# A four-stage megakernel on one core: fewer sends ahead of a root, a later repair gather, and expert rows added by transfers

## Chip, cores and metric

One NeuronCore of a Trainium2 chip. The metric is the device time of one execution in microseconds; lower is better. A profiled execution gives the trace.

## What is computed

The input is `x` of 4096 tokens by 128 channels. Four blocks follow one another, each of the form `x = x + f(layernorm(x))`:

```python
x = x + attn_a(_layernorm(x))   # cos, cumulative product over 8, layer norm, small FFN (16 -> 512 -> 128), layer norm
x = x + ffn(_layernorm(x))      # mixture of 8 experts, top 2
x = x + attn_b(_layernorm(x))   # linear attention, 16 heads, cos/sin features
x = x + ffn(_layernorm(x))      # the same experts again

def ffn(x):                     # 4096 tokens, 8192 (token, slot) pairs
    topk_vals, topk_idx = jax.lax.top_k(xf @ Wr.T, 2)
    w = jax.nn.softmax(topk_vals)
    sort_idx = jnp.argsort(topk_idx.reshape(-1))          # pairs in the order of their experts
    chunks = xf[sort_idx // 2].reshape(8, 1024, 128)      # equal pieces, whatever the counts
    h = jax.nn.gelu(jnp.einsum('ecd,edf->ecf', chunks, W1), approximate=False)
    eo = jnp.einsum('ecf,efd->ecd', h, W2).reshape(8192, 128)
    return zeros.at[sort_idx // 2].add(eo * w_sorted[:, None])
```

All inputs and outputs are fp32.

## The kernel before

**Layout.** `x_all` keeps all 4096 tokens in SBUF, as 8 groups of 512 tokens (`GT` = 4 tiles of 128). Each engine has its own instruction stream, written out by hand; semaphores join them. The order in the code is the order on each engine.

**Block 1** (`first_block`, one per engine) is a software pipeline over iterations g = -1 to 8. `head` works on group g+1, `tail` on group g, `late` on group g-1. POOL computes the roots `rstd_x`, `rstd_a`, `rstd_s`, `rstd_n` of the layer norms (L507, each with a shift at L508) and sends each normalised token row twice, once for each of its two slots, into the buckets of `xs_dram` in HBM by an indirect DMA of 128 rows (`write_rows`, L489): eight sends for each group. `send(g - 2, 0, EARLY)` stands ahead of the roots `a`, `s` and `x`, the rest behind them. DVE chooses the two experts of a token in 12 parts (`choose_next`), spread between its other work, and turns ranks into slots. Iteration 7 has `tail` and no `head`; iteration 8 only `late`, after which group 7 is sent.

**Route tables** (`find_buckets`, DVE): where in `xs_dram` each 512-token quad of the sorted order lies. A quad that crosses two buckets is repaired: 32 rows are gathered (L553, `fix_rows`), stored by SP (L400) behind the buckets and read from there. `gather_all` has a column per quad, four for single rows of the first quad and one for the repair.

**Experts** (`experts(run)`, run 0 and 1): 16 turns of 512 rows. POOL gathers rows (L553 to L558, L541), PE transposes them (L1441), DVE splits them into two fp32r parts (L818, L819), PE multiplies with W1 in three products for each of four chunks (L1446 to L1448), ACT applies Gelu (L685), PE multiplies with W2 (L1455), DVE weighs the rows (L1179), and POOL scatters them to `y_dram` by four indirect DMAs (L546).

**Attention** (`attention_step`, steps b = -1 to 10): `head` begins group b+1, `feat` makes features of group b, `tail` and `late` finish groups b-1 and b-2. A step's DVE stream begins with the roots' statistics of the `late` group, then `kvm` (L1305), `nrm` (L1311) and, per unit of features, `round_` (L1259), `less` (L1265) and `absolute` (L823). Between them DVE adds the two expert rows of group b+1 into `x_all` (`add_expert`, L1279) from `y_in`, which SP loads from `y_dram` (L418), and takes statistics of the sum (L1231). ACT makes sines (L717, L719) and one exponential (L726); each change between them loads a table of 1.28 us. POOL computes `rstd_a` for the late group (w = "t", L586), the product `vk` (L603) and its copy (L607), `rstd_x` for the head group (w = "h", L586), and sends the rows of group b-3 (L489).

The wait that sets POOL's order for these, in `attention_step`:

```python
                if head:
                    inverse_root_of("h", b.plus(1))
                if sent >= 0:
                    for s in range(SLOTS):
                        send_group(sent, s)
```

## Time and profile before

| what | value |
|---|---|
| median of 3 runs | 716.25 us (714.25 to 717.8) |
| profiled execution | 718.17 us, its span 716.4 us |
| mean granted TensorE clock | 0.898 |
| PE busy | 540.7 us |
| DVE busy | 460.2 us |
| POOL busy | 381.0 us |
| ACT busy | 361.7 us |
| chain that ended last | PE 46%, DVE 22%, POOL 12%, issue 9%, ACT 7%, DMA 3% |

The span begins with the first instruction and ends with the last; the execution's time has 1.8 us around it. The stages lie in it as follows: block 1 to about 187 us, the first experts' start at 190 and their end at 318, attention to 566, the second experts to 698, the last adds and stores to 716.

### The profile page before, as it was taken

What the parts mean: (1) busy time and instruction counts of PE and PEld (TensorE: products, weight loads), DVE (VectorE), ACT (ScalarE), POOL (GpSimd) and SP (SyncE); (2) the same over time, 40 slices, a digit from 0 to 9 for tenths busy, and PEclk for the clock granted to TensorE, in tenths of its full rate; (3) what the DMA queues carried; (4) which work ended last, traced back from release to release, by engine and by line L of the source; (5) the groups of instructions that cost most, each with busy time, mean ns of one, the idle gap of its engine ahead of it and who ended that gap; (6) DMA issues with size and microseconds to landing.
All of it is one profiled execution on the core that took longest, in us unless ns stands there. A gap on an engine that the chain in (4) does not pass through costs nothing.

```text
span 716.4 us, 11265 instructions
## 1 busy us (share of the span) xinstructions
PE 540.7 (75%) x3688; PEld 398.6 (56%) x3698; DVE 460.2 (64%) x1679; ACT 361.7 (50%) x584; POOL 381.0 (53%) x483
## 2 busy tenths in 40 slices
PE   1768888874389999935789888988853289999940
PEld 1335444442179999924545564656523169999940
DVE  7879888855234545525799999999834425445415
ACT  2556666641045455414888788778722025546510
POOL 5214777777627777640122155456554627777650
PEclk9979999995689999976899999999975589999985
DMA  6993100011114334331001011000010113433319
GB/s 201 421 425 156 35 32 31 31 36 45 47 54 130 115 112 122 107 111 37 30 31 31 2 60 45 17 31 28 27 39 26 43 54 101 140 114 101 101 42 346
DMA packets 33632, 65.54 MB, mean 91 GB/s; under 512 B 7593, under 2 KB 17073, under 8 KB 31537
## 3 DMA queue, kind: packets, MB, share of 16 engines
q1 hardware_dynamic: 22672, 39.22, 15.4%
q0 software_dynamic: 10912, 25.74, 11.5%
q8 instruction: 23, 0.38, 0.2%
q14 instruction: 25, 0.20, 0.1%
HBM read 28.45 MB, written 36.49 MB: 91 GB/s over the span
## 4 chain that ended last, share of the span: by engine, by line
PE 46%; DVE 22%; POOL 12%; issue 9%; ACT 7%; DMA 3%; SPq 0%; POOLq 0%; DVEq 0%
PE TB L1455 18%; POOL xs_dram L489 7%; PE F L1446 4%; PE F L1448 4%; PE F L1447 4%; PE TA L1441 3%; DVE pair L1265 2%; PE TA L1678 2%; PE F L1621 2%; ACT sm L631 1%; PE TB L1711 1%; DVE x_all L1279 1%; PE TA L1648 1%; POOL rstd_a L507 1%; DVE x_all L1295 1%
## 5 line engine op out<-in xcount | busy, mean ns | idle before, releaser
L546 POOL DMA_INDIRECT y_dram<-pair,scatter_idx x128 | 125.2, 978 | 59.8 <-issue 38.7
L1455 PE MATMUL TB<-ew,hid 128*128 128x128 f32 x1024 | 119.6, 275 | 0.0
L1455 PEld LDWEIGHTS TB<-ew,hid 128*128 128x128 f32 x1024 | 117.0, 192 | 0.4 <-ACT hid L685 0.4
L685 ACT ACTIVATE hid<-F 128x1024 f32<-128x1024 f32 x64 | 65.7, 1027 | 89.3 <-PE F L1448 89.3
L818 DVE CAST xt_part<-TA 128x512 fp32r<-128x512 f32 x32 | 22.1, 692 | 106.3 <-PE TA L1441 106.3
L489 POOL DMA_INDIRECT xs_dram<-features,slot_idx x64 | 65.5, 1023 | 22.4 <-issue 22.4
L489 POOL DMA_INDIRECT xs_dram<-row_buf,slot_idx x64 | 63.7, 996 | 20.9 <-issue 20.9
L1446 PE MATMUL F<-xt_part,ew_part 128*128 128x512 f32 x128 | 55.0, 429 | 3.0 <-DVE xt_part L819 3.0
L1448 PE MATMUL F<-xt_part,ew_part 128*128 128x512 f32 x128 | 52.3, 408 | 0.0
L1447 PE MATMUL F<-xt_part,ew_part 128*128 128x512 f32 x128 | 51.7, 404 | 0.0
L1493 PE MATMUL F<-w1k,identb 128*128 128x512 bf16 x171 | 45.0, 402 | 0.8 <-issue 0.3
L1259 DVE TENSOR_SCALAR pair<-F 128x1024 f32<-128x1024 f32 x32 | 38.8, 1214 | 9.2 <-PE F L1621 7.9
L1179 DVE TENSOR_TENSOR pair<-TB,weight 128x512 f32<-128x512 f32 x32 | 22.1, 691 | 35.0 <-PE TB L1455 34.3
L541 POOL DMA_INDIRECT pair<-xs_dram,gather_idx x28 | 27.2, 972 | 27.8 <-DVE gather_idx L1163 20.5
L1678 PE MATMUL TA<-features,pair 128*32 128x256 f32 x512 | 32.6, 411 | 12.3 <-issue 7.0
L1265 DVE TENSOR_TENSOR pair<-F,pair 128x1024 f32<-128x1024 f32 x32 | 38.8, 1211 | 0.2
L603 POOL TENSOR_TENSOR pair<-hid,order_key 128x512 f32<-128x512 f32 x8 | 11.7, 1458 | 48.7 <-ACT order_key L726 48.7
L682 ACT ACTIVATE half_tanh<-meta 128x4 f32<-128x4 f32 x32 | 6.7, 209 | 59.9 <-DVE meta L1161 59.7
L719 ACT ACTIVATE features<-pair,half_pi 128x1024 f32<-128x1024 f32 x32 | 36.5, 1141 | 0.1
L717 ACT ACTIVATE features<-pair 128x1024 f32<-128x1024 f32 x32 | 33.8, 1057 | 4.3 <-DVE pair L1265 4.2
L1621 PE MATMUL F<-ew_part,xt_part 128*128 128x512 f32 x96 | 28.8, 429 | 7.8 <-ACT xt_part L695 5.5
L1455 PE MATMUL TB<-w2t,hid 128*128 128x128 f32 x256 | 30.7, 278 | 3.8 <-ACT hid L649 3.8
(314 smaller groups left out, 1279.6 us busy)
## 6 DMA issues: line engine op xcount, KB each, us to landing
xs_dram<-features SPq DMA_DIRECT2D x16, 1056.0 KB, 24.2
ew<-in_L_ffn_W SPq DMA_DIRECT2D x32, 256.0 KB, 3.1
y_in<-y_dram SPq DMA_DIRECT2D x16, 256.0 KB, 2.9
features<-y_dram SPq DMA_DIRECT2D x16, 256.0 KB, 5.5
x_all<-in_L_attn_a_x SPq DMA_DIRECT2D x8, 256.0 KB, 5.8
y_dram<-pair,scatter_idx POOLq DMA_INDIRECT x128, 2.2
out_dram<-x_all SPq DMA_DIRECT2D x8, 256.0 KB, 5.8
xs_dram<-features,slot_idx POOLq DMA_INDIRECT x64
```

The lines of the kernel that those rows point to most:

```text
L489: g.indirect_dma_start(xs_dram[:, :], bass.IndirectOffsetOnAxis(idx[:, k:k + 1], 0), row, None).then_inc(signal, 16)
L546: g.indirect_dma_start(y_dram[:, :], bass.IndirectOffsetOnAxis(scatter_idx[s][:, t:t + 1], 0), expert_out[s][:, t, :], None).then_inc(scat ...
L685: a(hid[s][:, 2 * half:2 * half + 2, :], F[:, 2 * half:2 * half + 2, :], ACT.Gelu).then_inc(eh_ready, 1)
L1259: return MARK(v.tensor_scalar(dst, src, ROUND, ROUND, ALU.add, ALU.subtract))
L1265: v.tensor_tensor(dst, src, dst, ALU.subtract).then_inc(S["ang"], 1)
L1446: mm(dst, w[0], x[0], start=True, stop=False)
L1447: mm(dst, w[1], x[0], start=False, stop=False)
L1448: return mm(dst, w[0], x[1], start=False, stop=True)
L1455: ins = mm(dst[:, t * P:(t + 1) * P], hidden(c, t), w(c), start=(t == 0 and c == 0 and not onto), stop=(t == GT - 1 and c == 3))
L1493: mm(F[:, 0, :], identb[:, :], w1k[:, :], start=True, stop=True)
L1621: ins = mm(F[:, c, :], rows_in[:, chunk], wkf_part[w_part][:, :], **flags)
L1678: ins = mm(H_A[j * VW:(j + 1) * VW, a * 2 * P:(a + 1) * 2 * P].rearrange("p (s c) -> p s c", s=2), vk[b.q][:, a, t, j * VW:(j + 1) * VW], ...
```

## The change

1. In block 1 `EARLY` goes from 3 to 2, and in iteration 7 it is 6. In iteration 7 DVE does ten of the twelve choice parts ahead of the wait for `zs`, where four stood.
2. In the experts the eight single-row gathers of sets 0 and 1 come first, and the repair gather behind them; set 1 no longer reads a quad, so the wait for the repaired store moves to the third turn. `gather_all` grows by four columns.
3. In attention the expert rows of groups 1 to 7 are added into `x_all` by accumulating DMAs that POOL issues (`add_rows`), slot 0 three groups ahead, slot 1 two groups ahead and behind a wait for slot 0. DVE waits for slot 1 ahead of its statistics. Group 0 stays with `y_in` and DVE.
4. Ahead of the wait for the late group's root ACT issues a one-column Exp into `half_tanh`, which nobody reads there.

```diff
     NJ = H // HPC
-    EARLY = 3
+    EARLY = 2
     assert C == P and FC == 4 and EC == 4 and NJ == 4 and BPE == 2 and NI == 4 and NTS == 64 and NQ == 16
...
         scatter_idx = two("scatter_idx", [P, GT], I32)
-        y_in = two("y_in", [P, SLOTS, GT, C])
+        y_in = sb("y_in", [P, SLOTS, GT, C])
...
-        NL = QUADS + GT + 1
+        NL = QUADS + 2 * GT + 1
         first = sb("first", [P, NE])
...
         y_loaded = [sem(f"y_loaded{b}") for b in range(NG)]
-        y_in_loaded = [sem(f"y_in_loaded{q}") for q in range(2)]
+        y_in_loaded = sem("y_in_loaded")
+        y_added = [[sem(f"y_added{s}{q}") for q in range(2)] for s in range(SLOTS)]
         meta_ready, tanh_ready, weight_free = sem("meta_ready"), sem("tanh_ready"), sem("weight_free")
...
             experts(0)
-            for b in range(NG):
-                if b > 1:
-                    sp.wait_ge(S["y_used"], b - 1)
-                for s in range(SLOTS):
-                    sp.dma_start(y_in[b % 2][:, s, :, :], rows(y_dram, b * GT + s * NT)).then_inc(y_in_loaded[b % 2], 16)
+            for s in range(SLOTS):
+                sp.dma_start(y_in[:, s, :, :], rows(y_dram, s * NT)).then_inc(y_in_loaded, 16)
...
                     root("n", g - 1)
+                early = EARLY if head else 6
                 if g > 1 and tail:
-                    send(g - 2, 0, EARLY)
+                    send(g - 2, 0, early)
                 if head:
...
                 if g > 1:
-                    done = EARLY if tail else 0
+                    done = early if tail else 0
                     send(g - 2, done, SLOTS * GT - done)
...
                 pool.sem_inc(pool_held, 1)
+                for s in range(2):
+                    for t in range(GT):
+                        at = QUADS + s * GT + t
+                        g.indirect_dma_start(gathered[s][:, t, :], None, xs_dram[:, :],
+                                             bass.IndirectOffsetOnAxis(gather_all[:, at:at + 1], 0)).then_inc(gathered_in[s], 16)
                 g.indirect_dma_start(fix_rows, None, xs_dram[:, :],
-                                     bass.IndirectOffsetOnAxis(gather_all[0:GT * NE, QUADS + GT:QUADS + GT + 1], 0)).then_inc(fix_in, 16)
-                for t in range(GT):
-                    g.indirect_dma_start(gathered[0][:, t, :], None, xs_dram[:, :],
-                                         bass.IndirectOffsetOnAxis(gather_all[:, QUADS + t:QUADS + t + 1], 0)).then_inc(gathered_in[0], 16)
+                                     bass.IndirectOffsetOnAxis(gather_all[0:GT * NE, NL - 1:NL], 0)).then_inc(fix_in, 16)
                 pool.wait_ge(fix_stored, 16 * (run + 1))
-                issue_gather(1, gather_all[:, 1:2])
...
+            def add_rows(b, s):
+                if s == 1:
+                    pool.wait_ge(y_added[0][b % 2], 16 * (b // 2 + b % 2))
+                pool.sem_inc(pool_held, 1)
+                g.dma_start(x_all[:, tiles_at(b), :], rows(y_dram, b * GT + s * NT), accum_op=ALU.add).then_inc(y_added[s][b % 2], 16)
             def attention_step(b, head, feat, tail, late):
                 sent = b.off - 3
+                n = b.off
                 if late:
...
                                   scl[:, :, H:2 * H].unsqueeze(3).broadcast_to([P, GT, H, DH])).then_inc(S["krep"], 1)
+                if n < 0:
+                    for s in range(2):
+                        pool.wait_ge(scattered[s], 16 * GT * (NB // 2))
+                    pool.wait_ge(x_kept, NG)
+                    add_rows(1, 0)
+                    add_rows(2, 0)
                 if head:
                     inverse_root_of("h", b.plus(1))
+                if n + 3 < NG:
+                    if n >= 0:
+                        add_rows(n + 3, 0)
+                if n + 2 < NG:
+                    add_rows(n + 2, 1)
                 if sent >= 0:
...
+                if feat and late:
+                    a(half_tanh[0][:, 0:1], half_pi[:, :], ACT.Exp)
                 if late:
...
                     dve.wait_ge(logit_psum, g)
-                    for part in range(4):
+                    for part in range(4 if head or not tail else 10):
                         r = choose_next(part, r)
...
                     times_gamma(x1b[own], x1b[own], G2, x2g_ready)
-                    r = choose_next(9 if head else 4, r)
+                    r = choose_next(9 if head else 10, r)
                     dve.wait_ge(x2g_ready, g + 1)
...
                 if late and not head:
-                    for part in range(5 if tail else 4, 12):
+                    for part in range(11 if tail else 4, 12):
                         r = choose_next(part, r)
...
                 MARK(v.tensor_copy(wanted[:, 0:QUADS], place[:, :].rearrange("p (n t) -> p n t", t=GT)[:, :, 0]))
-                chain(v.tensor_copy(wanted[:, QUADS:QUADS + GT], place[:, 0:GT]))
+                chain(v.tensor_copy(wanted[:, QUADS:QUADS + 2 * GT], place[:, 0:2 * GT]))
                 chain(v.tensor_tensor(reached, at(wanted[:, :], NL), over(first[:, :], NL), ALU.is_ge))
...
                     x_h = x_all[:, h.tile():h.tile() + GT, :]
+                    if h.off > 0:
+                        if s == 1:
+                            dve.wait_ge(y_added[1][h.q], 16 * (h.off // 2 + h.q))
+                        return None
                     if s == 0:
-                        dve.wait_ge(y_in_loaded[h.q], h.turns(16 * SLOTS))
+                        dve.wait_ge(y_in_loaded, 16 * SLOTS)
                     else:
                         step.after(tok)
-                    ins = v.tensor_tensor(x_h, x_h, y_in[h.q][:, s, :, :], ALU.add)
+                    ins = v.tensor_tensor(x_h, x_h, y_in[:, s, :, :], ALU.add)
                     if s == 1:
                         ins.then_inc(S["y_used"], 1)
-                        dve.wait_ge(S["y_used"], h.n())
+                        dve.wait_ge(S["y_used"], 1)
                         return None
...
                 def turn(i, s):
-                    first_in = 16 * (GT if s == 0 else 1)
+                    first_in = 16 * GT
                     pe.wait_ge(gathered_in[s], i * 16 + first_in + run * (first_in + 16 * (NB // 2 - 1)))
```

### The order of instructions

POOL in iterations 6 and 7 of block 1, before, from `rstd_a` on; names stand for tiles, brackets for the semaphores waited for:

```order
L507 TENSOR_TENSOR rstd_a<-var_a,neg_half 128x4 [waits var_a]
L508 TENSOR_TENSOR shift_a<-neg_mean_a,rstd_a 128x4 [waits pool_steps]
L507 TENSOR_TENSOR rstd_s<-var_s,neg_half 128x4 [waits var_s]
L508 TENSOR_TENSOR shift_s<-neg_mean_s,rstd_s 128x4 [waits pool_steps]
L489 DMA xs_dram<-features,slot_idx 32800x132 x5
L507 TENSOR_TENSOR rstd_n<-var_n,neg_half 128x4 [waits var_n]
L508 TENSOR_TENSOR shift_n<-neg_mean_n,rstd_n 128x4 [waits pool_steps]
L489 DMA xs_dram<-features,slot_idx 32800x132 [waits slots_ready]
L489 DMA xs_dram<-features,slot_idx 32800x132 x2
L507 TENSOR_TENSOR rstd_s<-var_s,neg_half 128x4 [waits var_s]
L508 TENSOR_TENSOR shift_s<-neg_mean_s,rstd_s 128x4 [waits pool_steps]
L489 DMA xs_dram<-features,slot_idx 32800x132 x5
```

and with the change:

```order
L505 TENSOR_TENSOR rstd_a<-var_a,neg_half 128x4 [waits var_a]
L506 TENSOR_TENSOR shift_a<-neg_mean_a,rstd_a 128x4 [waits pool_steps]
L505 TENSOR_TENSOR rstd_s<-var_s,neg_half 128x4 [waits var_s]
L506 TENSOR_TENSOR shift_s<-neg_mean_s,rstd_s 128x4 [waits pool_steps]
L487 DMA xs_dram<-features,slot_idx 32800x132 x6
L505 TENSOR_TENSOR rstd_n<-var_n,neg_half 128x4 [waits var_n]
L506 TENSOR_TENSOR shift_n<-neg_mean_n,rstd_n 128x4 [waits pool_steps]
L487 DMA xs_dram<-features,slot_idx 32800x132 [waits slots_ready]
L487 DMA xs_dram<-features,slot_idx 32800x132 x5
L505 TENSOR_TENSOR rstd_s<-var_s,neg_half 128x4 [waits var_s]
L506 TENSOR_TENSOR shift_s<-neg_mean_s,rstd_s 128x4 [waits pool_steps]
L487 DMA xs_dram<-features,slot_idx 32800x132 x2
```

One send moves behind `rstd_a` and `rstd_s` in iteration 6; in iteration 7 three sends move ahead of `rstd_s`.

DVE in attention step 3, from the round of unit 1 to the statistics of the head group, before:

```order
L1259 TENSOR_SCALAR pair_1<-F 128x1024 [waits att_feat,att_proj_psum]
L880 TENSOR_TENSOR at_slot<-pick,TA 128x2x32 [waits noted,att_rank_psum]
L1279 TENSOR_TENSOR x_all<-x_all,y_in 128x512 [waits y_in_loaded0]
L884 TENSOR_REDUCE slot_f<-at_slot 128x2x4 [waits att_rank_read]
L1265 TENSOR_TENSOR pair_1<-F,pair_1 128x1024 [waits dve_steps]
L889 CAST slot_idx<-slot_f 128x2x4 [waits dve_steps]
L1279 TENSOR_TENSOR x_all<-x_all,y_in 128x512 [waits dve_steps]
L823 TENSOR_SCALAR pair_1<-pair_1 128x1024 [waits att_ang,att_y_used]
L1231 BN_STATS stats_x<-x_all 128x6 x4
```

and with the change:

```order
L1280 TENSOR_SCALAR pair_1<-F 128x1024 [waits att_feat,att_proj_psum]
L901 TENSOR_TENSOR at_slot<-pick,TA 128x2x32 [waits noted,att_rank_psum]
L905 TENSOR_REDUCE slot_f<-at_slot 128x2x4 [waits att_rank_read]
L1286 TENSOR_TENSOR pair_1<-F,pair_1 128x1024 [waits dve_steps]
L910 CAST slot_idx<-slot_f 128x2x4 [waits dve_steps]
L844 TENSOR_SCALAR pair_1<-pair_1 128x1024 [waits att_ang,y_added10]
L1252 BN_STATS stats_x<-x_all 128x6 x4
```

Both adds are gone, and the wait for the adding transfer is one ahead of L844, the former L823.

POOL between `vk` of step 3 and the next late root, with the change (before, the two transfers into `x_all` were not there):

```order
L611 TENSOR_TENSOR pair_1<-hid,order_key 128x512 [waits att_scale]
L615 COPY pair_1<-order_key 128x512
L586 TENSOR_TENSOR rstd_x<-var_x,neg_half 128x4 [waits att_var_h]
L588 TENSOR_TENSOR shift_x<-neg_mean_x,rstd_x 128x4 [waits pool_steps]
L602 DMA x_all<-y_dram 128x512
L602 DMA x_all<-y_dram 128x512 [waits y_added01]
L487 DMA xs_dram<-row_buf,slot_idx 32800x132 [waits att_slots]
L487 DMA xs_dram<-row_buf,slot_idx 32800x132 x3
L487 DMA xs_dram<-row_buf,slot_idx 32800x132 [waits att_slots]
L487 DMA xs_dram<-row_buf,slot_idx 32800x132 x3
L586 TENSOR_TENSOR rstd_a<-var_a,neg_half 128x4 [waits att_var_t]
L588 TENSOR_TENSOR shift_a<-neg_mean_a,rstd_a 128x4 [waits pool_steps]
L611 TENSOR_TENSOR pair_0<-hid,order_key 128x512 [waits att_scale]
```

The two transfers stand ahead of all eight sends of the step.

## Rows read from the trace of the kernel before

**Rows 1.** By stretch: length, busy us (x) of PE, PEld, DVE, ACT, POOL; clock, DMA share, GB/s
```profile
382.00:503.00 121.00, 104.57 (x876) 70.11 (x873) 113.90 (x325) 97.52 (x165) 56.77 (x62) 0.99 0.10 32
```

**Rows 2.** Timeline, POOL and one DVE row of block 1, iteration 5 to 6
```profile
117.53 1.11 POOL L507 TENSOR_TENSOR rstd_n<-var_n,neg_half 128x4 f32<-128x4 f32 x1 [0.72 <-DVE var_n L922]
...
122.27 0.16 DVE L922 TENSOR_SCALAR var_a<-mv_a 128x4 f32<-128x4 f32 x1
...
123.02 1.05 POOL L507 TENSOR_TENSOR rstd_a<-var_a,neg_half 128x4 f32<-128x4 f32 x1
...
134.63 1.10 POOL L507 TENSOR_TENSOR rstd_n<-var_n,neg_half 128x4 f32<-128x4 f32 x1 [0.72 <-DVE var_n L922]
```

**Rows 3.** Timeline, POOL, block 1's last iteration and what follows it
```profile
150.47 1.04 POOL L507 TENSOR_TENSOR rstd_n<-var_n,neg_half 128x4 f32<-128x4 f32 x1 [0.46 <-DVE var_n L922]
...
157.32 1.04 POOL L507 TENSOR_TENSOR rstd_s<-var_s,neg_half 128x4 f32<-128x4 f32 x1 [1.43 <-DVE var_s L922]
...
165.56 1.05 POOL L507 TENSOR_TENSOR rstd_n<-var_n,neg_half 128x4 f32<-128x4 f32 x1
...
186.57 0.96 POOL L489 DMA_INDIRECT xs_dram<-features,slot_idx  x1 [0.30 <-issue]
```

**Rows 4.** Timeline, DVE, block 1's last iteration, the first operation after xn
```profile
161.55 0.18 DVE L851 SCALAR_TENSOR_TENSOR rest<-pick,TA 128x32 f32<-128x32 f32 x1
```

**Rows 5.** Start of the experts: POOL, chain of waits, SP and PE
```profile
189.78 0.90 POOL L553 DMA_INDIRECT pair<-xs_dram,gather_all  x1 [2.25 <-DMA xs_dram<-features,slot_idx]
...
194.77 2.54 DMA pair<-xs_dram,gather_all
...
192.02 0.32 SPq L400 DMA_DIRECT2D xs_dram<-pair  x1
...
211.93 0.60 PE L1441 MATMUL TA<-ident,pair 128*128 128x128 f32 x4
```

**Rows 6.** Same place by stretches (columns of rows 1), and a product of the chain
```profile
195.25:197.25 2.00, 0.03 (x1) 0.00 (x0) 0.00 (x0) 0.00 (x0) 1.41 (x2) 1.00 0.23 53
...
198.75:199.50 0.75, 0.00 (x0) 0.00 (x0) 0.73 (x3) 0.00 (x0) 0.00 (x0) 0.50 0.11 33
...
200.31 0.43 PE F L1447
```

**Rows 7.** Chain of waits, attention step 3: start, us, engine and line
```profile
410.29 0.60 DVE x_all L1279
...
411.54 0.75 issue
```

**Rows 8.** Timeline, attention step 3, DVE
```profile
410.92 1.46 DVE L823 TENSOR_SCALAR pair<-pair 128x1024 int32<-128x1024 int32 x1
...
421.82 0.68 DVE L1392 TENSOR_TENSOR xt_part<-TB,xt_part 128x512 fp32r<-128x512 f32 x1
```

**Rows 9.** Timeline, attention steps 3 and 1, ACT
```profile
406.77 1.65 ACT L702 ACTIVATE row_buf<-x_all,shift_a,rstd_a 128x128 f32<-128x128 f32 x4 [2.48 <-POOL shift_a L588]
...
408.44 1.28 ACT L726 ACT_TABLE_LOAD   x1
...
409.95 0.58 ACT L729 ACTIVATE hid<-TA 128x512 f32<-128x512 f32 x1
...
415.70 1.06 ACT L717 ACTIVATE features<-pair 128x1024 f32<-128x1024 f32 x1 [0.79 <-DVE pair L1265]
...
367.94 1.06 ACT L717 ACTIVATE features<-pair 128x1024 f32<-128x1024 f32 x1 [0.36 <-DVE pair L1265]
```

**Rows 10.** Timeline, attention, POOL: steps 3, 1, and 3 to 4
```profile
410.12 1.70 POOL L603 TENSOR_TENSOR pair<-hid,order_key 128x512 f32<-128x512 f32 x1 [3.38 <-ACT order_key L726]
...
429.93 1.04 POOL L586 TENSOR_TENSOR rstd_a<-var_a,neg_half 128x4 f32<-128x4 f32 x1 [2.02 <-DVE var_a L1246]
...
360.52 1.08 POOL L603 TENSOR_TENSOR pair<-hid,order_key 128x512 f32<-128x512 f32 x1 [12.85 <-ACT order_key L726]
```

**Rows 11.** Timeline, attention step 3, PE: den matmuls
```profile
407.76 1.90 PE L1648 MATMUL TB<-features,q_split_mem 128*32 128x512 f32 x16
```

## The prediction, made before the kernel was run

> **What bounds the kernel now.** I read the share of time by stretch first. In attention steps 2 to 6 DVE is busy 113.90 us of 121.00, more than any other engine, at a granted clock of 0.99 [rows 1]: a DVE operation taken out there shortens the step until another engine becomes the bound. In block 1 the timeline of POOL shows a nearly closed row of work: from one `rstd_n` to the next are 17.10 us (117.53 to 134.63), of which 0.72 idle [rows 2]. From 165.56 to the last send at 186.57 POOL has no wait but the 0.30 between issues [rows 3]. The experts start on a chain: last writes, repair gather, four gathers, landing, transposes [rows 5]. Inside the experts, where PE is the bound, nothing changes.
>
> **Block 1.** A send costs 1.26 us of POOL (0.96 and 0.30 of issue) [rows 3]. Of the eight sends of an iteration three stand ahead of `rstd_a`, and now two. `rstd_a` began 5.49 after `rstd_n`; with one send less POOL would be there at 4.23. `var_a` leaves DVE at 122.27 + 0.16, so with the semaphore it cannot start before 4.99 [rows 2]. Behind `rstd_a` stand now six sends: POOL is free 10.89 + 1.26 = 12.15 later (before: 134.63 - 0.72 - 123.02 = 10.89), while `var_n` is there 11.61 after `rstd_a`. `rstd_n` then starts 0.54 behind its data, which leaves 4.45 from it to `rstd_a`. The period becomes 12.15 + 4.45 = 16.6 for 17.1. Over iterations 2 to 6 `rstd_a` gains 0.75 and four times 0.5, 2.8 in all. The sixth late send of iteration 6 takes 0.80 of it back (1.26 less the 0.46 of idle time there), so `rstd_n` of iteration 7 comes 2.0 earlier, at 148.4 [rows 3].
>
> In iteration 7 six sends stand ahead of `rstd_s`: with three the root and the sends took 5.49 [rows 2], with six 9.3, to 157.7. `var_s` is there at 157.25 - 2.8 = 154.4 and waits: `rstd_s` starts 0.3 later than the 157.32 of before. Two sends are left behind it instead of five. Six of DVE's choice operations stood behind `xn` from 161.55 on [rows 4]; at 0.2 and the gap each they took 1.3, and now fill its wait for ACT. `rstd_n` started 8.24 after `rstd_s`; less 1.3, and some 0.3 because POOL's five sends had ended last, it starts 6.6 after it, at 164.3. From there the 16 sends to 186.57 are as before. **1.3 us gained** (bounds: 0 if the six early sends cost all that, 2.8 if POOL's late sends hide better).
>
> **Experts' start, twice.** The repair gather leaves the front: the fourth gather of set 0 was issued at 194.77, 4.99 after the first of the row; as fourth instead of fifth it comes 1.24 earlier, and so does the first transpose. Set 1 has four gathers instead of one: its last is issued at 189.78 + 7 x 1.26 = 198.6 and lands 2.54 later, at 201.1; PE wants it behind its first twelve products, at 199.50 + 12 x 0.43 - 1.24 = 203.4 [rows 6]. The repair gather begins at 199.9; by the rows its store follows 2.24 later (192.02 - 189.78), at 202.1. With 2.54 for that landing too (an estimate), 0.8 of issue and 0.95 + 2.54 for the next gather, the rows of the third turn are there at about 209; PE takes them at 211.93 - 1.24 = 210.7 [rows 5]. That cover is 1.7 us; without it the third turn would be late. The index tables grow from 21 to 25 columns, tenths of a microsecond on DVE ahead of a wait that the last write ends [rows 5]. **2 x 1.24 = 2.5 us.**
>
> **Attention, DVE.** Fourteen adds leave DVE, two per step for groups 1 to 7. Each is 0.60 on the chain, 1.2 per step [rows 7]. Behind them stands a stall: L823, asked for at 410.92, takes 1.46, twice its usual 0.7, as POOL's L603 runs from 410.12 to 411.82; the chain shows it as 0.75 of issue [rows 7, 8, 10]. L603 alone takes 1.08 (step 1), beside the adds 1.70 [rows 10]. Now ACT has its Exp table early: the load began at 408.44, and L603 started 0.40 after its end (410.12 - 409.72) [rows 9, 10]. Without the load L603 begins at 408.84 and ends at 409.92. DVE reaches L823 at 410.92 - 1.20 = 409.72, waits 0.2 and ends it at 410.53, where `stats_x` began at 412.29: 1.76 earlier. The rule of the Trainium skill, SBUF — State Buffer, section Who interferes with whom, is that DVE and GpSimd hold their shared port pair for a whole instruction, whoever starts first; the trace agrees, since L823 gets going when L603 ends. By it the stall can also grow (first rival).
>
> **Attention, ACT and PE.** The load of 1.28 moves into the wait of 2.48 ahead of the late group's normalisation, with 0.2 for the small activation; it fits by 1.0 [rows 9]. But ACT's next copy waits for PE, which ends at 407.76 + 1.90 = 409.66 [rows 11], so ACT is only 0.27 earlier (409.95) to the next load. What it gains is the wait of 0.79 ahead of 415.70: together 1.06 up to the normalised group. DVE comes to L1392 without a wait, at 421.82 [rows 8]; with 1.76 off it is still behind ACT. So a step loses 1.75.
>
> **Attention, POOL.** In steps 3 and 4 POOL issues two adds ahead of its eight sends, in step 5 one. The trace has no direct transfer issued by POOL. Its nearest rows are the indirect ones, 0.96 and 0.30, at least; at most I take 2.5, twice that. I take 1.26, as the descriptors are also one per partition row: 2.53 against an idle time of 2.02 [rows 10]. `rstd_a` of steps 4 and 5 then starts 0.5 late. ACT hides that (its copy waits for PE), but L603 starts 0.5 later and L823 again waits for it: 1.2 gained there in place of 1.75. In steps 0 to 2 no sends follow, and the idle time of 12.85 us there (step 1) [rows 10] hides them. Landing: an add is issued a step ahead of its use, over 13 us; DMA: Bandwidth & Descriptors of the Trainium skill, Anatomy of one DMA, would give 2.0 us and 0.6 for 256 KB, an estimate that nothing here hangs on. SP loses 14 issues that nobody waited for.
>
> Sum: steps 2, 3 and 6 give 1.75 each, steps 4 and 5 1.2 each, 7.65. Step 1, where ACT waited only 0.36 for DVE [rows 9], gives 0.4. Step 0 I count as nothing (at most 1.2). Step 7 has no adds and gets ACT's 0.27. **8.3 us** (bounds 3 to 10).
>
> **The sum.** 1.3 + 2.5 + 8.3 = 12.1 us. The profiled execution took 718.17 (its span 716.4 and 1.8 around it) and becomes 706.1. It stands 1.9 above the median of 716.25, so I predict 704.1. A measurement of this kernel tells 0.5%, 3.6 us, from no change.
>
> **Rivals.**
> 1. *The stall stays.* If DVE comes to L823 a tenth after L603's end, L607 (0.6 us) has begun and L823 waits for both. Steps 2, 3 and 6 then gain 0.9 and steps 4 and 5 0.6, 3.9 instead of 7.65: a total of 8.4, 707.9. For it: the two come within 0.2 us of each other. Against it: at 410.92 the waiting L823 went ahead of L607. Chance 0.20.
> 2. *The clock stays up at the experts' start.* TensorE's granted clock is still 1.00 (2.4 GHz) at 197.25, after filler matmuls that ended at 195.3, and 0.50 (1.2 GHz) from 198.75; the first product starts at 199.50 and twelve run at 0.43 [rows 6]. Started 1.24 earlier, they begin at 198.3, ahead of the fall. If it then doesn't fall, twelve products lose half of 0.43, 2.5 us, in each run: 5 more, 699.1. Against: work at that moment need not hold the level. Chance 0.17, with smaller parts of it likely.
> 3. *The adds crowd POOL: slower.* With an issue of c us an add, `rstd_a` is 2(c + 0.3) - 2.02 late in steps 4 and 5 and c + 0.3 - 2.1 in step 6. ACT and DVE hide 1.5 of each. The loss is 5c - 9.1, and eats the whole 12.1 at c = 4.2. At c = 5.5 it is 18.4, less 12.1: 722.6. For it: no row has this kind of transfer. Against: 128 descriptors cost 0.96, and these are no more. Chance 0.06 for that, 0.05 for a c near 3, 5.9 lost, 710.0.
> 4. *Nothing beyond the gathers*, since ACT, not DVE, sets attention's steps: 2.5 and at most 0.27 a step, 712.1 to 713.7. Against: ACT waits for DVE in steps 3 and 1 [rows 9]. Chance 0.06.
>
> The forecast keeps 0.46. Faster by over 0.5% (below 712.7) is 0.46 + 0.20 + 0.17 + 0.05 = 0.88, within it 0.06, slower 0.06. The range, 698.5 to 710.5, takes in the forecast's bounds of block 1 and attention and rivals 1 and 2.
>
> **What would show it.** `rstd_n` in block 1 every 16.6 us; the last one 1.3 earlier. The experts' first transposes start 6.3 us behind their first gather, for 7.5. From `rstd_a` to `rstd_a` attention steps of 22.7 us (3) and 23.3 (4), for 24.5; L823 in the middle of a step under 1.0; POOL's adds near 0.96 each and `rstd_a` idle 2.0 before, none after. The forecast is wrong if the adds take over 2 us each, if attention shrinks by under 4 us, or if a gather of the third turn ends PE's wait.

## The result

| | before | with the change |
|---|---|---|
| median of four runs each, same chip | 717.02 us (714.25 to 717.94) | 706.5 us (705.62 to 707.07) |
| span of the profiled execution | 716.4 us | 704.6 us |

The ratio is 0.9866 with a 95% interval of 0.9836 to 0.9896: 9.6 us faster (7.5 to 11.8). Forecast: 704.1, range 698.5 to 710.5.

The total lies in the forecast's range, with 12.1 us of gain forecast, 9.6 measured by the ratio and 11.8 between the two profiled executions. Its parts came out otherwise. Between points that both traces have:

| stretch | before | after | gained | forecast |
|---|---|---|---|---|
| start to the experts' first gather | 189.78 | 190.45 | -0.67 | 1.3 |
| first gather to attention's first `rstd_x` | 135.46 | 131.56 | 3.9 | 1.24 |
| that `rstd_x` to the second run's first gather | 243.31 | 238.39 | 4.9 | 8.3 |
| that gather to the end | 147.85 | 144.20 | 3.65 | 1.24 |

### The profile after

The timeline of POOL in block 1: start, duration, engine and line, operation, idle time before it.

```profile
119.39 1.54 POOL L487 DMA_INDIRECT xs_dram<-features,slot_idx  x1 [0.54 <-issue]
...
122.22 1.04 POOL L505 TENSOR_TENSOR rstd_a<-var_a,neg_half 128x4 f32<-128x4 f32 x1
...
134.38 1.17 POOL L505 TENSOR_TENSOR rstd_n<-var_n,neg_half 128x4 f32<-128x4 f32 x1
...
149.99 1.04 POOL L505 TENSOR_TENSOR rstd_n<-var_n,neg_half 128x4 f32<-128x4 f32 x1
...
159.22 1.04 POOL L505 TENSOR_TENSOR rstd_s<-var_s,neg_half 128x4 f32<-128x4 f32 x1
...
165.76 1.04 POOL L505 TENSOR_TENSOR rstd_n<-var_n,neg_half 128x4 f32<-128x4 f32 x1 [2.13 <-DVE var_n L943]
```

`rstd_n` of iteration 2 began at 65.94 before and at 66.81 here, 0.87 later; the change does not reach it, so distances are counted from it. The one of iteration 7 came 84.53 behind it and now 83.18; the last one 99.62 and now 98.95. Of 1.35 us gained by iteration 7, that iteration gave half back: its six sends leave no idle time ahead of `rstd_s`, and then POOL has only two sends left and idles 2.13 [rows 3].

The experts' start, PE and POOL, and the same place by stretch (columns as in [rows 1]: length, busy us of PE, PEld, DVE, ACT and POOL, granted clock):

```profile
190.45 0.99 POOL L555 DMA_INDIRECT pair<-xs_dram,gather_all  x1 [2.23 <-DMA xs_dram<-features,slot_idx]
...
196.83 0.66 PE L1466 MATMUL TA<-ident,pair 128*128 128x128 f32 x4 [0.43 <-DMA pair<-xs_dram,gather_all]
...
199.00 0.51 PE L1471 MATMUL F<-xt_part,ew_part 128*128 128x512 f32 x1 [1.51 <-DVE xt_part L840]
199.34 0.40 PE L1472 MATMUL F<-xt_part,ew_part 128*128 128x512 f32 x1
...
202.33 3.74 PE L1480 MATMUL TB<-ew,hid 128*128 128x128 f32 x32
...
205.04 0.96 POOL L540 DMA_INDIRECT pair<-xs_dram,gather_idx  x1 [3.67 <-DMA xs_dram<-pair]
```

```profile
196.50:198.99 2.49, 0.66 (x4) 0.42 (x4) 1.43 (x4) 0.00 (x0) 1.88 (x2) 1.00 0.25 59
198.99:201.89 2.90, 2.89 (x12) 2.30 (x13) 0.09 (x2) 2.52 (x3) 1.82 (x2) 1.00 0.21 48
```

The transposes begin 6.38 us behind the first gather (before: 7.57). More than that: the twelve products with W1 behind them take 2.9 us where they took 5.3, since the granted clock stays at 1.00 (2.4 GHz), where it had been 0.50 (1.2 GHz) [rows 6]. From the first gather to W2's first product (L1480) are 11.88 us, 15.80 before; in the second run 12.23 and 15.81. The third turn's gather waits 3.67 for the repaired rows, and its transposes still run at 208.68 without a wait.

In the second run the transposes begin 6.84 behind the gather (before: 7.51) and wait for nothing. The 22 products that PE runs ahead of them, only to be busy (L1616, called fillers from here on), took 7.75 us there and last until the transposes begin; in the first run they took 6.73:

```profile
559.64 7.75 PE L1616 MATMUL F<-w1k,identb 128*128 128x512 bf16 x22 [13.36 <-DMA xs_dram<-row_buf,slot_idx]
567.24 0.60 PE L1466 MATMUL TA<-ident,pair 128*128 128x128 f32 x4
```

Attention, steps 3 and 4, the timelines of ACT, POOL, DVE and PE:

```profile
398.30 1.28 ACT L742 ACT_TABLE_LOAD   x1
399.45 1.03 POOL L586 TENSOR_TENSOR rstd_a<-var_a,neg_half 128x4 f32<-128x4 f32 x1 [12.37 <-DVE var_a L1267]
...
402.71 1.08 POOL L611 TENSOR_TENSOR pair<-hid,order_key 128x512 f32<-128x512 f32 x1 [1.96 <-ACT order_key L747]
...
403.74 0.61 POOL L615 COPY pair<-order_key 128x512 f32<-128x512 f32 x1
```

```profile
403.83 1.07 DVE L844 TENSOR_SCALAR pair<-pair 128x1024 int32<-128x1024 int32 x1
404.82 0.86 DVE L1252 BATCH_NORM_STATS2 stats_x<-x_all 128x6 f32<-128x128 f32 x4
```

```profile
408.80 3.45 PE L1703 MATMUL TA<-features,pair 128*32 128x256 f32 x60 [1.45 <-issue]
...
431.93 5.35 PE L1703 MATMUL TA<-features,pair 128*32 128x256 f32 x64 [1.46 <-issue]
```

```profile
428.50:431.93 3.43, 1.97 (x19) 1.76 (x17) 3.40 (x12) 3.42 (x4) 0.32 (x1) 1.00 0.00 0
431.93:436.00 4.07, 4.07 (x45) 2.65 (x49) 4.07 (x14) 3.43 (x6) 3.23 (x5) 0.58 0.25 30
```

Read together: DVE's stall at L844 is 0.38 (1.07 for 0.69), where L823 had lost 0.75 [rows 7, 8]. But from `rstd_a` to `rstd_a`, steps 2 to 6 take 24.20, 23.17, 24.69, 23.11 and 24.40 us (before: 24.14, 24.48, 24.55, 24.59, 24.77). Steps 3 and 5 gain 1.3 and 1.5, steps 2 and 4 nothing, step 6 0.4. The 64 products of L1703 differ in the same way: 3.66 us in steps 0, 1, 3 and 5, but 5.31, 5.35, 5.35 and 5.23 in steps 2, 4, 6 and 7. Ahead of them PE pauses 1.4 to 1.5 us in steps 2 to 7, and in the slow ones the granted clock falls as they begin (0.57 to 0.60 over their first 4 us). The fillers below test whether this is the cause. Before, two steps had this, 0 (5.28) and 6 (5.35).

The 14 adding transfers took POOL 0.88 to 1.37 us each (median 0.98) and landed 4.0 to 7.1 us after issue:

```profile
L602 POOL DMA_DIRECT2D x_all<-y_dram x14: 881/982/1372, 315.8 to 457.9; - x14
...
DMA to landing us min/median/max: 4.0/4.6/7.1
```

### The profile page after: what moved, and what is told of

It is laid out like the page before. It is cut to its first block, busy times and chain, and to the rows that moved or that the text cites. A ratio compares the mean times of both kernels' runs of the same rounds, so it can differ in the third digit from the quotient of the medians.

```text
span 704.6 us, 11280 instructions
## 1 busy us (share of the span) xinstructions
PE 538.7 (76%) x3698; PEld 395.3 (56%) x3698; DVE 451.6 (64%) x1665; ACT 362.3 (51%) x590; POOL 396.2 (56%) x503
## 4 chain that ended last, share of the span: by engine, by line
PE 32%; DVE 8%; ACT 6%; issue 4%; POOL 3%; DMA 2%; SPq 1%; POOLq 0%; DVEq 0%
PE TB L1480 8%; PE TA L1703 4%; PE F L1471 2%; PE F L1473 2%; PE F L1472 2%; POOL xs_dram L487 2%; PE F L1646 2%; PE TA L1673 2%; PE TA L1466 2%; PE TB L1673 2%; PE TB L1736 1%; PE F L1616 1%; DVE x_all L1320 1%; DVE stats_a L1252 1%; DMA features<-y_dram 1%
## 5 line engine op out<-in xcount | busy, mean ns | idle before, releaser
L1480 PE MATMUL TB<-ew,hid 128*128 128x128 f32 x1024 | 119.6, 275 | 0.0
L1480 PEld LDWEIGHTS TB<-ew,hid 128*128 128x128 f32 x1024 | 116.9, 192 | 0.3 <-ACT hid L704 0.3
L1471 PE MATMUL F<-xt_part,ew_part 128*128 128x512 f32 x128 | 53.0, 414 | 3.0 <-DVE xt_part L840 3.0
L1473 PE MATMUL F<-xt_part,ew_part 128*128 128x512 f32 x128 | 50.4, 394 | 0.0
L1472 PE MATMUL F<-xt_part,ew_part 128*128 128x512 f32 x128 | 49.9, 389 | 0.0
L1518 PE MATMUL F<-w1k,identb 128*128 128x512 bf16 x179 | 48.3, 412 | 0.0
L1703 PE MATMUL TA<-features,pair 128*32 128x256 f32 x512 | 35.9, 442 | 14.0 <-issue 7.3
L1703 PEld LDWEIGHTS TA<-features,pair 128*32 128x32 f32 x512 | 20.5, 126 | 27.6 <-issue 13.8
L1616 PE MATMUL F<-w1k,identb 128*128 128x512 bf16 x44 | 14.5, 506 | 27.9 <-DMA xs_dram<-features,slot_idx 14.6
L1480 PE MATMUL TB<-w2t,hid 128*128 128x128 f32 x256 | 30.8, 279 | 3.5 <-ACT hid L668 3.5
```

What stands on the lines that cost most here:

```text
L1471: mm(dst, w[0], x[0], start=True, stop=False)
L1472: mm(dst, w[1], x[0], start=False, stop=False)
L1473: return mm(dst, w[0], x[1], start=False, stop=True)
L1480: ins = mm(dst[:, t * P:(t + 1) * P], hidden(c, t), w(c), start=(t == 0 and c == 0 and not onto), stop=(t == GT - 1 and c == 3))
L1518: mm(F[:, 0, :], identb[:, :], w1k[:, :], start=True, stop=True)
L1703: ins = mm(H_A[j * VW:(j + 1) * VW, a * 2 * P:(a + 1) * 2 * P].rearrange("p (s c) -> p s c", s=2), vk[b.q][:, a, t, j * VW:(j + 1) * VW], ...
```

## The experiments

Three sets of four kernels, each set on one chip beside runs of the kernel before. Ratios are to those; 0.1% is 0.7 us. Their medians are 714.89, 714.15 and 715.98 us, for 717.02 of the four above.

### Each part alone

Each of the four is the kernel before with the hunks of one numbered part of the change.

**Part 1**, block 1.

> The kernel before with part 1 of the change alone (EARLY 2, six early sends and ten choice parts in iteration 7). Theory of the prediction: block 1 ends 1.3 us earlier, time 1.3 us lower. Rival, from the profile after: six early sends make rstd_s of iteration 7 late (159.22 there against 157.32 before), the last rstd_n comes no earlier, time within 0.7 us of before. Told apart in the trace by the distance from the rstd_n of iteration 2 to the last one: 99.6 us before, 98.3 by the theory, 98.9 or more by the rival.

Ratio 0.9976 (0.9950 to 1.0001), about 1.7 us. The last `rstd_n` comes 99.01 behind that of iteration 2: 0.6 gained where the theory had 1.3, so the rival (98.9 or more) holds. The rest of the 1.7 lies within the interval.

**Part 2**, the gathers' order.

> The kernel before with part 2 alone (single-row gathers first, repair gather behind). Theory of the prediction: 1.24 us at each of two starts, 2.5 us in all, the first twelve products of a run still 0.43 us apart. Rival: PE's pause between the chain and the first products is shorter, TensorE is granted its full clock through the start, the twelve products come every 0.23 us, and each start gives some 3.9 us, 7 to 8 us in all.

Ratio 0.9965 (0.9943 to 0.9987), 2.5 us. First gather to W2's first product: 11.80 and 12.22 us, products 0.23 apart, so the mechanism is the rival's. Its size of 7 to 8 us is not: the profile of before, at 15.80 and 15.81, was an unlucky execution. Parts 1, 3 and 4 alone have the old start, with 14.5 to 14.6 in the first run and 12.95 to 12.98 in the second. Against these part 2 gains 3.5 us, not 7.6.

**Part 3**, the adding transfers.

> The kernel before with part 3 alone (expert rows of groups 1 to 7 added by transfers). Theory of the prediction: attention 7 to 8 us shorter, each full step 1.2 to 1.75 us. Rival, from the profile after: a full step is 1.35 us shorter where TensorE keeps its full clock through the 64 products of L1678 (3.66 us) and not shorter where the clock falls at their start (5.35 us); with half of the steps of the second kind, 4 to 5 us in all. Second rival: the transfers crowd POOL, time above before.

Ratio 0.9949 (0.9926 to 0.9973), 3.6 us. Steps 2 to 6: 22.87, 22.90, 23.48, 24.40, 23.02. The one long step is the one whose 64 products took 5.14 instead of 3.66. POOL was not crowded out. The steps at the full clock are 1.1 to 1.8 us shorter than before, as the theory had it, but the total misses its 7 to 8 us: three of the eight groups of products met the half clock (in steps 0, 5 and 7).

**Part 4**, the Exp.

```diff
+                if feat and late:
+                    a(half_tanh[0][:, 0:1], half_pi[:, :], ACT.Exp)
```

> The kernel before with part 4 alone (the one-column Exp ahead of ACT's wait). Theory of the prediction: ACT ends its early part 0.27 us earlier, under 1 us in all. Rival: without part 3 the end of DVE's adds sets the step, ACT waits anyway, time within 0.3 us of before.

Ratio 0.9958 (0.9939 to 0.9976), 3.0 us: both expectations missed. Steps 2 to 6: 23.69, 23.90, 23.98, 23.98, 24.18, some 0.55 shorter each. All eight groups of products took 3.66 us here, but that is not where the gain comes from: against the kernel before with fillers (below), which has no slow group either, the stretch from attention's first `rstd_x` to the second run's first gather is 239.11 us for 242.25. DVE and POOL in step 4, first here and then with part 3 alone:

```profile
432.17 1.16 POOL L603 TENSOR_TENSOR pair<-hid,order_key 128x512 f32<-128x512 f32 x1 [1.96 <-ACT order_key L728]
...
433.27 0.61 POOL L607 COPY pair<-order_key 128x512 f32<-128x512 f32 x1
...
434.53 0.69 DVE L825 TENSOR_SCALAR pair<-pair 128x1024 int32<-128x1024 int32 x1
```

```profile
433.21 0.69 DVE L840 TENSOR_SCALAR pair<-pair 128x1024 int32<-128x1024 int32 x1
433.56 1.29 POOL L609 TENSOR_TENSOR pair<-hid,order_key 128x512 f32<-128x512 f32 x1 [3.38 <-ACT order_key L743]
```

Before, POOL's product began just ahead of DVE's conversion, which took 1.46 [rows 8, 10]. The Exp alone moves POOL's two operations ahead of the conversion; the missing adds alone move the conversion ahead of POOL's. Either removes the stall whole. Both together put them side by side again: L615 starts 0.09 ahead of L844 and L844 takes 1.07.

### Parts of the whole change

**Without the Exp**: the two lines above taken out of the changed kernel.

> The changed kernel without part 4 (no one-column Exp). The prediction counted part 4 as a gain of 1.06 us, so without it the time is about 1 us higher. Rival, from the traces of parts 3 and 4 alone: with the adds gone the Exp moves POOL's copy of vk onto DVE's L844 (1.07 us there in the changed kernel, 0.69 with part 3 alone), so without it a full step is 0.25 us shorter (22.9 for 23.1 us where TensorE keeps its clock) and the time 1 to 1.5 us lower.

Ratio 0.9902 (0.9872 to 0.9931) against 0.9866 (0.9836 to 0.9896) for the whole: the intervals overlap. Steps 2, 4 and 6, whose products ran at the full clock, took 22.88, 23.45 and 23.02, 69.35 in all; the same steps with the Exp and the full clock took 22.66, 23.61 and 23.09 in the run with four early sends, 69.36. So the rival falls, and in these steps part 4 adds nothing to part 3. Steps 3 and 5 (24.52 and 24.49) met the half clock here. In the total the kernel is 2.6 us above the whole change, where the theory had 1; with overlapping intervals and falls in other steps that shows neither a gain nor its absence.

**Fillers in attention's pause.**

```diff
+                    pe.wait_ge(S["qkv_used"], b.k(3, 4))
+                    for _ in range(6):
+                        mm(H_A[:, :], identb[:, :], w1k[:, :], start=True, stop=True)
                     pe.wait_ge(S["feat"], b.k(1, 4))
-                    pe.wait_ge(S["qkv_used"], b.k(3, 4))
```

> The changed kernel with six bf16 products of 512 columns into H_A, which nobody reads, ahead of the 64 products of L1703 in each attention step, in PE's pause of 1.46 us. Clock theory (the missing 3.4 us of attention are falls of TensorE's clock after that pause, at 384, 432, 480 and 504): the 64 products take 3.66 us in every step, full steps are 23.1 us each, time 4 to 6 us lower. Rival (the long and short steps come from something else, or the fillers end too late): steps still alternate between 23.1 and 24.5, or all become longer, time the same or higher.

One wait moves ahead of the fillers with them. Ratio 0.9809 (0.9781 to 0.9837), about 4 us below the whole change, the lower end of what was expected. PE in step 4, and the stretches of the pause and of the 64 products:

```profile
432.07 1.46 PE L1699 MATMUL TA<-w1k,identb 128*128 128x512 bf16 x6
433.66 3.66 PE L1705 MATMUL TA<-features,pair 128*32 128x256 f32 x64
```

```profile
431.00:433.66 2.66, 2.53 (x17) 1.55 (x17) 2.63 (x10) 2.65 (x4) 0.28 (x1) 1.00 0.00 0
433.66:437.32 3.66, 3.66 (x65) 2.05 (x66) 3.66 (x11) 3.48 (x6) 2.84 (x4) 1.00 0.17 26
```

All eight groups of products take 3.66 us; steps 2 to 6 take 22.64, 23.17, 23.60, 22.66 and 23.09, 115.16 against the changed kernel's 119.57. More PE work, less time: the clock theory is shown for attention. The profiled execution of this kernel was the slowest of its seven (704.64, median 701.06); in it the clock fell at both experts' starts (13.33 and 13.39 to W2's first product).

**A shorter chain ahead of the experts**: `range(22)` becomes `range(14)` ahead of `turn(0, 0)`.

> The changed kernel with 14 fillers for 22 ahead of the experts' first transposes, so that PE pauses some 3.6 us longer ahead of them. Clock theory of the experts' start: the clock has fallen by the first products, they come 0.43 us apart for a time, and each start is 2 to 3 us longer, 4 to 6 us in all. Rival (the 2.5 to 3.9 us of a start come from the gather's place alone): time within 1 us of the changed kernel, first products 0.23 us apart.

Ratio 0.9898 (0.9869 to 0.9926), about 2.3 us above the whole change, with intervals that overlap. PE and the clock at the first start:

```profile
199.26 0.79 PE L1466 MATMUL TA<-ident,pair 128*128 128x128 f32 x4 [1.94 <-DMA pair<-xs_dram,gather_all]
201.56 0.79 PE L1471 MATMUL F<-xt_part,ew_part 128*128 128x512 f32 x1 [1.51 <-DVE xt_part L840]
202.15 0.63 PE L1472 MATMUL F<-xt_part,ew_part 128*128 128x512 f32 x1
202.57 0.63 PE L1473 MATMUL F<-xt_part,ew_part 128*128 128x512 f32 x1
```

```profile
198.00:199.50 1.50, 0.24 (x2) 0.24 (x3) 0.00 (x0) 0.00 (x0) 1.20 (x2) 1.00 0.18 45
199.50:201.00 1.50, 0.55 (x4) 0.18 (x2) 0.88 (x2) 0.00 (x0) 1.20 (x2) 0.55 0.31 82
201.00:203.00 2.00, 1.44 (x3) 1.16 (x4) 0.64 (x3) 1.37 (x2) 1.39 (x3) 0.50 0.16 40
```

A longer pause ahead of the transposes (1.94 us, 0.43 in the changed kernel), and the products are 0.43 apart again: 14.22 and 13.40 to W2's first product, 3.5 more over both. The theory's mechanism is there, its 4 to 6 us are not. Its attention steps 2 to 6 took 22.64, 23.17, 23.60, 22.64 and 23.10, although nothing was changed there: which steps meet the half clock is not a property of the attention code.

**Four early sends** in iteration 7: `early = EARLY if head else 4`.

> The changed kernel with four early sends in iteration 7 for six. Six made rstd_s start at 159.22 with no idle time ahead of it, 1.9 us later than before. Theory: with four, rstd_s comes some 1.9 us earlier, and the last rstd_n with it as far as DVE's work allows, 0.7 to 1.4 us (98.95 us from the rstd_n of iteration 2 becomes 97.6 to 98.3); time 0.5 to 1.4 us lower. Rival: the two sends moved behind rstd_s then stand ahead of the last rstd_n and it comes no earlier, time the same.

Ratio 0.9837 (0.9805 to 0.9869), 2.1 us below the whole change by intervals that overlap. This total alone would not show it, since attention's stretch was also 2.2 us shorter in the profiled execution (236.23 for 238.39), with two slow groups of products instead of four. The trace of block 1 is sharper. The last `rstd_n` comes 96.79 behind that of iteration 2 (67.93 to 164.72), 2.2 us earlier than with six, more than expected:

```profile
157.78 1.04 POOL L505 TENSOR_TENSOR rstd_s<-var_s,neg_half 128x4 f32<-128x4 f32 x1
...
164.72 1.05 POOL L505 TENSOR_TENSOR rstd_n<-var_n,neg_half 128x4 f32<-128x4 f32 x1
```

With four sends on either side of `rstd_s` POOL idles nowhere, and all eight are done ahead of the last `rstd_n`. `rstd_s` itself comes 6.71 behind its `rstd_n`, for 9.23.

### Putting them together

**Fillers and four early sends.**

> The changed kernel with six fillers ahead of L1703 and four early sends in iteration 7. Theory: the two gains lie in different stages and add up: full steps of attention 23.1 us with 3.66 us for the 64 products in every step (3 to 5 us), the last rstd_n 96.8 us after that of iteration 2 (2.1 us), time 5 to 7 us below the changed kernel. Rival: a later start of the experts meets the clock at another point and gives a part back, under 4 us in all.

699.31 us (698.83 to 699.98), ratio 0.9775 (0.9746 to 0.9803): about 16 us below the kernel before, and the interval lies wholly below the changed kernel's. Steps 2 to 6 took 22.65, 23.17, 23.59, 22.66 and 23.10 us, and the last `rstd_n` came 96.77 behind that of iteration 2. W2's first product came 13.49 and 12.22 us behind the first gather: at the first start the clock fell during its twelve products. The stretch of these steps, with the clock at 1.00 throughout:

```profile
380.00:496.00 116.00, 109.56 (x915) 71.48 (x919) 108.42 (x325) 98.89 (x173) 61.53 (x71) 1.00 0.17 36
```

**Fillers at the experts' start too**: `range(22)` becomes `range(24)`, and six more stand behind `turn(0, 0)`.

> The kernel of the run above with 24 fillers for 22 ahead of the experts' first transposes and six more between these and the first products, where PE pauses 1.51 us for DVE's split. Theory: with no pause the clock is full at both starts in every execution; W2's first product comes 11.9 us after the first gather (11.88 and 12.23 in the changed kernel, up to 13.4 with the six attention fillers), time 0.5 to 2 us lower. Rival: the fillers push the first products, each start 0.3 to 1 us longer.

Ratio 0.9796 (0.9766 to 0.9826), no better. The clock was full from the transposes on in both runs, and yet W2's first product came at 12.77 and 12.69, 25.46 us over both starts for 25.71 in the kernel above: the chain of fillers, part of it at half clock, ended late, and the transposes began 7.33 and 7.28 us after the first gather, for 6.43 and 6.78. Both sides are true, and they cancel. The chain at the first start:

```profile
191.00:193.00 2.00, 2.00 (x6) 0.61 (x5) 0.00 (x0) 0.00 (x0) 1.70 (x2) 0.50 0.26 68
195.00:197.00 2.00, 2.00 (x11) 0.98 (x10) 0.00 (x0) 0.00 (x0) 1.51 (x2) 1.00 0.26 68
```

**The fillers in the kernel before.**

> The kernel before with the same six fillers ahead of its 64 products L1678. Theory: the kernel before loses less to such falls (two of eight steps in its profile, 5.3 us for 3.66), full steps stay near 24.5 us since DVE sets them, time 1 to 3 us lower; then the whole change with the clock held is worth 24.5 less 23.1 a step, 7.4 us over five steps, as the prediction's attention term had it. Rival: the fillers help before as much as after (4 to 6 us), and the change is worth no more with the clock held than without.

Ratio 1.0014 (0.9995 to 1.0034): nothing gained, less than the theory's 1 to 3 us. Steps 2 to 6 stay at 24.15, 24.49, 24.57, 24.56 and 24.78. Step 6 had taken 24.77 with its products at 5.35 us and takes 24.78 with them at 3.66: where DVE sets the step, a fall costs nothing. These products before, and with the fillers:

```profile
488.66 5.35 PE L1678 MATMUL TA<-features,pair 128*32 128x256 f32 x64 [1.40 <-issue]
```

```profile
488.02 3.66 PE L1680 MATMUL TA<-features,pair 128*32 128x256 f32 x64
```

**A longer chain in the kernel before**: `range(22)` becomes `range(32)`.

> The kernel before with 32 fillers for 22 ahead of the experts' first transposes, which fills PE's 2.07 us pause ahead of them; gathers in the old order. Clock theory: W2's first product comes 13.1 us after the first gather at both starts, for 15.8 in the profile of before and 14.5 and 12.95 in three other kernels with the old start, time 1 to 5 us lower. Rival: the pause of 1.5 us behind the transposes is enough for the clock to fall, both starts stay at 14.5 or more, time the same.

Ratio 1.0009 (0.9988 to 1.0030). The clock was held, the first products came 0.23 apart, and W2's first one at 13.32 and 12.98. In the second run that is what the old chain gave in three of the other kernels; in the first it is 1.2 less. So the clock can be held at both starts, but in the total it does not show, and the 1 to 5 us of the theory did not come.

## Why the prediction held in its total, and where its steps failed

1. **Block 1: 1.3 forecast, 0.6 to 0.7 measured.** The step that failed is the period: 16.84, 16.72 and 16.85 us over iterations 3 to 6, and not 16.6. Take the last: behind `rstd_a` it took the 12.16 us worked out (12.15), but ahead of it 4.69 instead of 4.45. The first of the two sends took 1.54 us there, where it had taken 1.03, so POOL and not DVE's data set that root. So iteration 7 began 1.35 earlier and not 2.0. Inside it both terms held: 9.23 from `rstd_n` to `rstd_s` (9.3), 6.54 to the last `rstd_n` (6.6). Six early sends, which the forecast took as they stood, are two too many: four give 2.2 us more.

2. **Experts' start: 2.5 forecast, 2.5 by the ratio of part 2 alone (0.9 to 4.1), but by another way.** The 1.24 of the gather's place are there in the first run (6.38 for 7.57 to the transposes). In the second only 0.67 are (6.84 for 7.51), a step that failed: the chain of fillers ended no earlier than the gathers landed, and so set the start. On top the clock stayed up, the second rival, given 0.17: fully in the trace of the changed kernel. The rows it was priced from came from one execution in which both starts ran at half clock; in the other four kernels with the old order and the old chain only the first did. So 7.5 us between the two profiles are 3.5 against parts 1, 3 and 4 alone: some 1.9 from the gather's place over both starts, the rest from the clock at the first.

3. **Attention: 8.3 forecast, 4.9 measured, 9.2 with the clock held.** With fillers in both kernels, from the first `rstd_x` to the second run's first gather, 242.25 us become 233.02, and steps 2 to 6 lose 1.51, 1.32, 0.97, 1.90 and 1.69, 7.4 in all for a forecast of 7.65. The DVE mechanism was right. The split over the steps was not (1.75, 1.75, 1.2, 1.2 and 1.75 forecast), so part of that agreement is luck. The step that failed is the clock in this stage, taken as it stood: the forecast left out that PE's slow groups of products, covered by DVE before (step 6 above), are no longer covered once DVE has less to do: a fall now makes its step 1.1 to 1.6 us longer (24.20, 24.69 and 24.40 for 22.64, 23.60 and 23.09). Four falls cost the changed kernel 5.4 us (238.39 less 233.02); the two of before 1.1 (243.31 less 242.25).

4. **The stall.** It shrank to 0.38, not 0.2, in the way of the first rival at half its size: DVE came 0.09 after POOL's copy. The Trainium skill, SBUF — State Buffer, section Who interferes with whom, has whoever issues first hold the shared pair for its whole instruction. The trace agrees: L615 takes its usual 0.61, and L844 ends 0.55 us after it, as L823 ended 0.56 after L603 before.

5. **The adding transfers: as forecast.** 0.98 and 0.30 of issue make 1.28 for the 1.26 taken, so the rival on the other side falls. With one add in step 5 `rstd_a` of step 6 still had 0.81 idle. They landed 4.6 us after issue and not the estimate's 2.6; the measurement decides, and as forecast nothing hung on it.

6. **The Exp: 1.06 us a step on ACT's path forecast, nothing seen in the steps beside part 3.** Alone it is worth 3.0 us, since then it removes the stall. The forecast took its early start of POOL's product as a help against the stall; without it, and with the adds gone, there is no stall at all (0.69 in part 3 alone).

So an attention term too high by what the clock took and an experts term too low by what the clock gave made a sum that fitted between the two profiles, 11.8 for 12.1, by luck. Against starts as parts 1, 3 and 4 alone have them, an estimate from the traces is 0.7 + 3.5 + 4.9 = 9.1 us, near the 9.6 of the ratio. The profiled execution of before was also some 2 us above its median; such falls are the likely cause, which was not measured by itself. What decides which pause meets a fall stays open: kernels with the same attention code had them in steps 2, 4, 6 and 7, or 0 and 7 alone. How much of one kernel's spread (712.67 to 719.34 over 33 runs of before, mean clock 0.909 in the fastest and 0.896 in the slowest) is this was not separated.

## What to carry to other kernels

Work taken off the engine that sets a step uncovers what the others lost unseen, here PE's products at half clock: look at the granted clock again after a gain elsewhere, and fill PE's regular pauses with products nobody reads, counted so that they end before the wait does. Price a stage from several executions when its clock can fall, not from one. Two edits that each remove the same stall need not add up in the steps they share, and may put the two operations side by side again.

## What the hardware showed beyond the forecast

- Behind pauses of 1.4 to 1.5 us in PE's work the granted clock went from 1.00 to 0.50 in some steps and not in others, at the same pause; in the changed kernel a fall cost 1.6 to 1.7 us on the 64 products behind it. With six fillers in the pause (1.46 us together) there was none in any of the eight steps, in the traces of four kernels.
- A transfer of 256 KB that adds into SBUF costs POOL 0.98 us to issue and lands after 4.6, for 0.96 and some 2.3 us of an indirect one of 128 rows.
- DVE's operation on 1024 int32 columns (L844) takes 0.69 us, and 1.07 or 1.46 beside a POOL operation that began first.
